# Second layer of a two-layer transformer kernel: a turn's order as one written list, scores one window ahead, turned rows kept from the prologue

## The chip, the cores and the metric

The kernel runs on one core of one Trainium2 chip. The metric is the device time of one execution in microseconds (us). In the rows PE is TensorE (PEld its weight loads), DVE is VectorE, ACT is ScalarE, POOL is GpSimd, SP is SyncE. PSUM has eight banks, which the program indexes as `ps[:, bank, :]`.

## What is computed

The input x is 8 batches of 512 rows of 128 numbers. Layer 0 is a causal attention with 16 heads plus a small feed-forward part. Layer 1, which the change touches, is, cut to what matters here:

```python
xn = layernorm(x)
# linear attention over Chebyshev features of degree 0..10
q, k, v = split(xn @ w_in.T)                  # 16 heads of 8
tq, tk = cheb(clip(q * s)), cheb(clip(k * s)) # T_{m+1} = 2 x T_m - T_{m-1}
cheb = (tq * beta) @ (tk^T @ v) @ w_out.T
# windows of 128 rows, 8 heads of 64
xr = rmsnorm(xn) * gamma_light                # rows scaled once more
o  = softmax(q' k'^T) v'   per window         # q', k', v' from xr
light = o @ wo_light
# routing: coordinate descent over 512 scores per batch, then top 256 / top 128
s = xn @ routing_token; 50 rounds; top_k
x = x + cheb + light + heavy(selected rows)   # heavy attention: last stage
```

## The kernel before, in words

`layer1` works batch by batch. Each engine has its own instruction stream, and all of them are written from the same plan: a list of steps (name, number). One call of `turn(i, plan, a)` issues one plan. In turn i the windows of batch i are attended (steps `scores`, `turned_scores`, `weigh`, `turn_out`, `project_out`, each for w = 0 to 3), the projections and the Chebyshev part of batch i+1 are made (the front pieces), and the rows of batch i+2 are normalised (`norm`). Turn -2 holds only `norm`; turn -1 only front, `norm` and routing; turns 0 to 6 all of it; turn 7 is a list of its own (`last_l1_plan`). Before the turns a prologue normalises every batch once, turns it with TensorE transposes and makes the routing scores.

What each step is, with the lines of the profile of the kernel before:

- `scores` w: TensorE makes the 8 heads' 128x128 scores (L1155) into banks 0 and 1; VectorE takes the maximum (L1416) and subtracts it (L1418) into `below`.
- `turned_scores` w: 8 TensorE transposes of `below` (L1163) back into banks 0 and 1; ScalarE's exponential into `PT` (L1279).
- `weigh` w: TensorE, `PT` by the values (L1172) into banks 2 and 3; VectorE divides by the row sums (L1426, L1428) into `o`.
- `turn_out` w: 4 TensorE transposes of `o` (L1178); ScalarE copies them to `oT` (L1283).
- `project_out` w: TensorE (L1184), then a VectorE addition into x (L1437).
- Front: `turn_xn` (L1085, copy by ScalarE L1233), `turn_xr` (L1089, L1236), `cheb_k/q/v` (L1095, L1091), `local_q` (L1099), `local_k` (L1101), `local_v` (L1103, VectorE copy L1371), `keys` and `queries` (squares on ScalarE L1211, products on VectorE L1358 and L1366), `sum_keys` (L1113), `kv` (about twenty small VectorE instructions, L1385 to L1404, the last of which releases `cheb_out`), `cheb_out` (L1131, copied by ScalarE L1257), `cheb_project` (L1137, VectorE addition L1409).
- Routing: pairs of `sum` on TensorE (L1195) and `cut` on VectorE (L1467), with a `rebase` of six small VectorE instructions after seven of them, up to turn 3; in turns 4 to 7 `pick` on VectorE (L1489, L1490).

Front pieces rotate through banks 4 to 6. Each engine executes its own stream in order, so a step that is not ready holds back everything behind it on that engine.

What sets the order: `l1_turn_plan` deals the front pieces (`FRONT`, weighted by `COST`) into the gaps between the window steps (`GAPS`), puts the VectorE-heavy steps of `BESIDE` next to them, and `over` spreads the routing slots evenly over the list. `scores` w+1 is issued after `turn_out` w and the pieces in its gap; on TensorE it waits for `oT_made`, because `turn_out` writes bank 0, which the scores use:

```python
def turn_bank(i):
    return 6 if i == B - 1 else 0
...
if i < B - 1 or n == 0:
    pe.wait_ge(oT_made, upto(b, T, n))
```

Of the kernel before, what the change touches and what calls it, by code (L numbers as in the profile page):

```python
# [841 lines left out]
FRONT = ([("turn_xn", 0), ("turn_xr", 0), ("cheb_k", 0), ("cheb_q", 0), ("cheb_v", 0)]  # L842
         + [("local_q", c) for c in range(4)] + [("local_k", 0), ("local_k", 1)] + [("sum_keys", t) for t in range(T)]
         + [("kv", 0), ("local_k", 2), ("kv", 1), ("local_k", 3), ("kv", 2)] + [("local_v", c) for c in range(3)] + [("cheb_out", n) for n in range(3)] + [("local_v", 3)]
         + [("cheb_project", r) for r in range(4)])
COST = {"sum_keys": 0.75, "cheb_project": 0.5, "kv": 0}
# [2 lines left out]
BESIDE = {(0, "turned_scores"): [("keys", 0)], (0, "weigh"): [("keys", 1)], (0, "turn_out"): [("keys", 2), ("queries", 0)],
          (1, "scores"): [("keys", 3), ("queries", 1)], (1, "turned_scores"): [("keys", 4), ("queries", 2)],  # L850
          (1, "weigh"): [("queries", 3)], (1, "turn_out"): [("queries", 4)],
          (3, "scores"): [("norm", 0)], (3, "turn_out"): [("norm", 1)]}
# [9 lines left out]
def l1_turn_plan(windows, front, norm, i):  # L862

    pieces = list(FRONT) if front else []
    each = sum(COST.get(name, 1) for name, _ in FRONT) / (T * sum(GAPS.values()))
    steps, due, done = [], 0, 0  # L870
    for w in range(T):
        for name, gap in GAPS.items():
            if windows and name == "project_out" and w < T - 1:
                steps.append(("scores", w + 1))
            if windows and (name, w) not in steps:
                steps.append((name, w))
            due += gap * each
            beside = [step for step in BESIDE.get((w, name), ()) if (norm if step[0] == "norm" else front)]
            while pieces and done < due - 1e-6:
                steps.append(pieces.pop(0))  # L880
                done += COST.get(steps[-1][0], 1)
                steps.extend(beside[:1])
                beside = beside[1:]
            steps.extend(beside)
    if i < -1:
        return steps
    return over(steps, routing_slots(i), steps.index(("cheb_out", 0)) if i < CUT_TURNS else len(steps))
# [974 lines left out]
```

## Time and profile before

| | us |
|---|---|
| median of 3 runs (lowest, highest) | 1082.75 (1081.99, 1086.28) |
| the profiled execution | 1079.15 |
| its span | 1077.6 |
| TensorE busy | 949.0 (88%) |
| VectorE busy | 761.3 (71%) |
| ScalarE busy | 470.8 (44%) |
| mean granted TensorE clock, share of full | 0.964 |

The second layer's prologue starts at about 440 us of the span, turn -1 at 457, turn 0 at 492, turn 7 at 868, and the heavy stage at 913. Turns 0 to 6 take 52 to 56 us each. In a timeline row the columns are: start, duration (of the group), engine, line, operation, tile written and tiles read, shape, count, and in brackets the idle time before it with what ended it. TensorE records two matmuls for an fp32 matmul and one for a transpose, so the 8 heads of `scores` or `weigh` show as x16. The duration of a matmul group runs until its results are out; two groups' starts tell how fast TensorE takes them.

### The profile page before, as it was taken

How to read it: one execution, taken by the hardware profiler on the slowest of the kernel's cores; microseconds unless marked ns; L12 is line 12 of the kernel's file. 1: busy time of each engine (PE TensorE's matmuls, PEld its weight loads, DVE VectorE, ACT ScalarE, POOL GpSimd, SP SyncE). 2: the span in 40 equal slices, each digit the busy share in tenths (PEclk: the TensorE clock that was granted, in tenths of full speed). 3: DMA queues.
4: the chain of work that ended last, by engine and by line, in shares of the span. 5: the costliest groups of instructions: out<-in, count | busy, mean ns of one | idle time of the engine just before them, and what ended most of it. 6: DMA issues, size and time to landing. Idle time of an engine off the chain costs nothing. (4 is left out here: it accounts for less than half of the span.)

```text
span 1077.6 us, 20865 instructions
## 1 busy us (share of the span) xinstructions
PE 949.0 (88%) x7827; PEld 646.6 (60%) x7882; DVE 761.3 (71%) x2139; ACT 470.8 (44%) x829; POOL 45.8 (4%) x60
## 2 busy tenths in 40 slices
PE   4489999999999998779898989898989885899996
PEld 2345555565555654347585757574757575788885
DVE  5687878888787869675666666668788764566653
ACT  2057676666657666445252525251525111223231
POOL 8000101010000000000000000000000000000000
PEclk9899999999999999899999999998999886899999
DMA  5452314122222300000000000000000000000000
GB/s 138 95 128 47 68 40 64 43 51 62 47 50 44 72 9 2 3 3 1 1 1 2 2 2 1 2 3 2 1 2 2 2 1 1 1 21 11 21 11 20
DMA packets 34933, 28.86 MB, mean 27 GB/s; under 512 B 5264, under 2 KB 33648, under 8 KB 34832
## 3 DMA queue, kind: packets, MB, share of 16 engines
q1 hardware_dynamic: 34832, 27.52, 11.7%
q8 instruction: 63, 1.03, 0.4%
q14 instruction: 38, 0.31, 0.1%
HBM read 18.10 MB, written 8.45 MB: 25 GB/s over the span
## 5 line engine op out<-in xcount | busy, mean ns | idle before, releaser
L670 DVE TENSOR_REDUCE l_mx<-ps 128x1 f32<-128x512 f32 (+3 forms) x352 | 213.9, 636 | 59.4 <-PE ps L459 57.8
L558 ACT ACTIVATE l_PT<-ps 128x512 f32<-128x512 f32 x320 | 185.1, 596 | 107.0 <-PE ps L483 105.8
L455 PE MATMUL ps<-l_kS,l_qS 128*128 128x256 bf16 (+3 forms) x489 | 119.0, 302 | 8.8 <-DVE l_mx L670 8.6
L479 PE MATMUL ps<-l_qS,l_kS 128*128 128x128 bf16 (+3 forms) x480 | 109.3, 294 | 1.3 <-DMA l_qS<-l_mT 1.3
L459 PE MATMUL ps<-maskb,identb 128*128 128x128 bf16 (+2 forms) x352 | 86.6, 246 | 10.3 <-DMA l_kS<-by_feature 8.1
L455 PEld LDWEIGHTS ps<-l_kS,l_qS 128*128 128x128 bf16 x512 | 45.9, 98 | 79.8 <-DVE l_mx L670 44.8
L497 PE MATMUL ps<-l_PT,l_va 128*32 128x512 f32 (+3 forms) x1024 | 88.7, 442 | 0.2 <-ACT l_PT L558 0.2
L483 PE MATMUL ps<-maskb,identb 128*128 128x256 bf16 (+1 forms) x320 | 80.5, 251 | 2.9 <-DMA l_qS<-l_mT 1.0
L1172 PEld LDWEIGHTS ps<-l_lv,l_PT 128*128 128x128 f32 x512 | 64.1, 200 | 20.5 <-issue 15.1
L1172 PE MATMUL ps<-l_lv,l_PT 128*128 128x65 f32 x512 | 65.4, 283 | 5.7 <-issue 3.7
L1279 ACT ACTIVATE l_PT<-ps 128x1024 f32<-128x1024 f32 x32 | 32.7, 1023 | 75.3 <-PE ps L1163 75.3
L479 PEld LDWEIGHTS ps<-l_qS,l_kS 128*128 128x128 bf16 x512 | 44.2, 99 | 31.2 <-DMA l_qS<-l_mT 2.9
L1283 ACT COPY l_oT<-ps 128x512 f32<-128x512 f32 x32 | 18.7, 584 | 91.0 <-PE ps L1178 91.0
L1416 DVE TENSOR_REDUCE l_mx<-ps 128x8 f32<-128x1024 f32 x32 | 39.1, 1223 | 20.7 <-PE ps L1155 19.8
L1371 DVE COPY l_lv<-ps 128x512 f32<-128x512 f32 x32 | 21.8, 681 | 39.5 <-PE ps L1103 39.0
L497 PEld LDWEIGHTS ps<-l_PT,l_va 128*32 128x32 f32 x1024 | 23.4, 108 | 32.8 <-issue 30.9
L1155 PEld LDWEIGHTS ps<-l_lk,l_lq 64*128 64x128 f32 x512 | 32.6, 196 | 15.4 <-ACT l_oT L1283 10.1
L1163 PEld LDWEIGHTS ps<-ident,l_below 128*128 128x128 f32 x256 | 29.9, 147 | 19.1 <-DVE l_below L1418 11.7
L1184 PE MATMUL ps<-wol,l_oT 128*128 128x128 f32 x256 | 38.9, 299 | 2.7 <-ACT l_oT L1283 2.7
L1103 PE MATMUL ps<-wkvl,l_xlT 128*128 128x512 f32 x64 | 35.5, 638 | 6.4 <-ACT l_ob L1257 6.2
L1178 PE MATMUL ps<-ident,l_o 128*128 128x128 f32 x128 | 22.4, 302 | 20.8 <-DVE l_o L1428 20.2
L1418 DVE TENSOR_TENSOR l_below<-ps,l_mx 128x1024 f32<-128x1024 f32 x32 | 39.2, 1224 | 1.1
...
## 6 DMA issues: line engine op xcount, KB each, us to landing
...
```

What stands on the lines that cost most here:

```text
L455: pe.matmul(ps[:, bank, x * N:(x + 1) * N], lhsT=q[:, h, qt * P:(qt + 1) * P], rhs=k[:, h, 0:N], start=x == 0, stop=False)
L459: pe.matmul(diagonals, lhsT=g.identb[:], rhs=g.maskb[:, 0:1, :].to_broadcast([P, X, P]), start=False, stop=True).then_inc(scored, 1)
L479: pe.matmul(ps[:, bank, c:c + N], lhsT=kS[a][:, h, kt * P:(kt + 1) * P], rhs=qS[a][:, h, kt * P:S], start=c == 0, stop=False)
L483: pe.matmul(diagonals, lhsT=g.identb[:], rhs=g.maskb[:, 1:2, :].to_broadcast([P, len(blocks), P]), start=False, stop=True).then_inc(st_mad ...
L497: ins = pe.matmul(ps[32 * hh:32 * hh + 32, BANK_O, kt * P:S], lhsT=va[a][:, kt, 4 * grp + hh, :], rhs=PT[:, u % PT_SLOTS, c:c + (T - kt) * ...
L558: act.activation(PT[:, n % PT_SLOTS, :], ps[:, BANK_S + (b * N_EXP + n) % SLOTS, :], ACT.Exp).then_inc(exped, 1)
L670: dve.tensor_reduce(mx[:, grp % 2, qt, heads[0]:heads[-1] + 1], ps[:, BANKS_MAX[(b * N_MAX + n) % 3], 0:len(heads) * (qt + 1) * P].rearran ...
L1103: ins = pe.matmul(full, lhsT=xlT[:, tok], rhs=g.wkvl[:, 512:1024], start=True, stop=True)
L1172: ins = pe.matmul(ps[:, 2 + par, c * (HDL + 1):(c + 1) * (HDL + 1)], lhsT=PT[:, par, c * P:(c + 1) * P], rhs=lv[a][:, n, h, :], start=True ...
L1184: ins = pe.matmul(out, lhsT=oT[:, c, :], rhs=g.wol[:, c, :], start=c == 0, stop=c == 3)
L1416: link(dve.tensor_reduce(mx[:], scores, AX.X, ALU.max))
L1418: dve.tensor_tensor(below[:].rearrange("p b c k -> p (b c) k"), scores, mx[:].rearrange("p (h a) -> p h a", a=1).to_broadcast([P, HL, P]), ...
```

## The change

1. A turn's order is one written list, `TURN_ORDER`, which is filtered for turns -2 and -1. `FRONT`, which sets the rotation of the banks, is read from it. `GAPS`, `COST` and `BESIDE` go. The routing slots are spread over the list by `over` as before.
2. `turn_out` writes bank 2 in turns 0 to 6 instead of bank 0, and `scores` waits for `exped` (the exponential of the window before) instead of `oT_made`; in the list `scores` w+1 stands right behind `weigh` w.
3. The turned normalised rows which the prologue makes for the routing scores are kept (`xnT_all`, in the memory of `xr`) and are the operand of `cheb_k/q/v`. `turn_xn`, its ScalarE copy and the tiles `xn` and `xnT` go. `norm` makes the rows `xr_now` in one step from x with a combined scale. The copy of `xr_now` to its place (`keep`) now stands in the next turn, after the three projections that read the old contents of that place.

```diff
-FRONT = ([("turn_xn", 0), ("turn_xr", 0), ("cheb_k", 0), ("cheb_q", 0), ("cheb_v", 0)]
...
-GAPS = {"scores": 4, "turned_scores": 3, "weigh": 2, "turn_out": 2, "project_out": 0.4}
...
+TURN_ORDER = [(name, int(n)) for name, n in (step.split(".") for step in """
+    scores.0 cheb_v.0 cheb_k.0 cheb_q.0 turn_xr.0 keys.0 turned_scores.0 queries.0 keys.1 local_k.0 local_q.0 keys.2
...
+    project_out.1 turned_scores.2 kv.0 local_v.0 kv.1 local_v.1 weigh.2 scores.3 local_v.2 local_k.2 turn_out.2 kv.2
+    local_k.3 turned_scores.3 project_out.2 cheb_out.0 cheb_out.1 cheb_out.2 keep.0 weigh.3 cheb_project.0 cheb_project.1
...
+    steps = [step for step in TURN_ORDER if (windows if step[0] in OF_WINDOWS else norm if step[0] == "norm" else front)]
+    return over(steps, routing_slots(i), steps.index(CUTS_END) if i < CUT_TURNS else len(steps)) if i >= -1 else steps
...
-        xnT_all = [tq[:, 1 + b, :] for b in range(B)]
+        xnT_all = [g.xnT_all[:, b * T * (D + 1):b * T * (D + 1) + S] for b in range(B)]
...
-            bank_of[name, n] = 4 + turning
+            bank_of[name, n] = 4 + turning if (name, n) in opens else bank_of[name, 0]
...
         def turn_bank(i):
-            return 6 if i == B - 1 else 0
+            return 6 if i == B - 1 else 2
...
-                    if name == "turn_xn":
-                        pe.wait_ge(xn_made, upto(b, 1, 1))
-                        for t in range(T):
-                            ins = pe.transpose(ps[:, bank, t * P:(t + 1) * P], xn[:, t, :], g.ident[:])
...
-                        pe.wait_ge(xnT_made, upto(b, 1, 1))
                         for t in range(T):
-                            ins = pe.matmul(ps[:, bank, t * P:(t + 1) * P], lhsT=xnT[:, t * P:(t + 1) * P],
+                            ins = pe.matmul(ps[:, bank, t * P:(t + 1) * P], lhsT=xnT_all[b][:, t * P:(t + 1) * P],
...
                         if i < B - 1 or n == 0:
-                            pe.wait_ge(oT_made, upto(b, T, n))
+                            pe.wait_ge(exped, upto(b, T, n))
...
-                            ins = dve.tensor_scalar(xr_now[:, t, :], xn[:, t, :], scale[:, 2, t:t + 1], None, ALU.mult)
+                            ins = dve.tensor_scalar(xr_now[:, t, :], g.xs[:, bass.ds(b * T + t, 1), :], scale[:, 0, t:t + 1],
+                                                    scale[:, 1, t:t + 1], ALU.subtract, ALU.mult)
                         ins.then_inc(xr_made, 1)
+                    elif name == "keep":
                         dve.wait_ge(xr_made, upto(b, 1, 1))
+                        dve.wait_ge(k_proj, upto(b, 1, 1))
+                        dve.wait_ge(q_proj, upto(b, 1, 1))
+                        dve.wait_ge(v_proj, upto(b, 1, 1))
                         link(dve.tensor_copy(g.xr[:, bass.ds(b * T, T), 0:D], xr_now[:]))
```

How the order moves is shown at three places. Line numbers of the changed kernel differ: L1128 is `scores`, L1136 `turned_scores`, L1145 `weigh`, L1151 `turn_out`, L1157 `project_out`, L1104 `cheb_out`, L1110 `cheb_project`, L1076 `local_v`, L1073 `local_k`, L1168 `sum`.

First, TensorE at the tail of turn 0, from `weigh` 2 to `weigh` 3, before:

```order
L1172 MATMUL ps<-l_lv,l_PT 128x65 x8
L1103 MATMUL ps<-wkvl,l_xlT 128x512
L1178 MATMUL ps<-ident,l_o 128x128 x4
L1103 MATMUL ps<-wkvl,l_xlT 128x512
L1155 MATMUL ps<-l_lk,l_lq 128x128 x8
L1195 MATMUL ps<-l_part,l_kblk 128x1
L1184 MATMUL ps<-wol,l_oT 128x128 x4
L1131 MATMUL ps<-l_tq,l_kvd 32x512 x32
L1163 MATMUL ps<-ident,l_below 128x128 x8
L1131 MATMUL ps<-l_tq,l_kvd 32x512 x12
L1103 MATMUL ps<-wkvl,l_xlT 128x512
L1172 MATMUL ps<-l_lv,l_PT 128x65 x8
```

And in the changed kernel, the same stretch of turn 0 on TensorE:

```order
L1145 MATMUL ps<-l_lv,l_PT 128x65 x8
L1168 MATMUL ps<-l_part,l_kblk 128x1
L1128 MATMUL ps<-l_lk,l_lq 128x128 x8
L1076 MATMUL ps<-wkvl,l_xlT 128x512
L1073 MATMUL ps<-l_xlT,wkvl 128x512
L1151 MATMUL ps<-ident,l_o 128x128 x4
L1073 MATMUL ps<-l_xlT,wkvl 128x512
L1136 MATMUL ps<-ident,l_below 128x128 x8
L1168 MATMUL ps<-l_part,l_kblk 128x1
L1157 MATMUL ps<-wol,l_oT 128x128 x4
L1104 MATMUL ps<-l_tq,l_kvd 32x512 x44
L1145 MATMUL ps<-l_lv,l_PT 128x65 x8
```

Between `weigh` 2 and `turn_out` 2 stood one `local_v`; now `scores` 3, a `local_v` and a `local_k` stand there. `turned_scores` 3 stood inside `cheb_out` and stands before it; the `local_v` behind `cheb_out` has gone further back.

Second, TensorE at the start of turn 0, before:

```order
L1155 MATMUL ps<-l_lk,l_lq 128x128 x8
L1085 MATMUL ps<-ident,l_xn 128x128 x4
L1089 MATMUL ps<-ident,l_xr_now 128x128 x4
L1195 MATMUL ps<-l_part,l_kblk 128x1
L1095 MATMUL ps<-wt,l_xnT 128x128 x4
L1163 MATMUL ps<-ident,l_below 128x128 x8
L1091 MATMUL ps<-l_xnT,wt 128x512
```

And in the changed kernel, TensorE at the start of turn 0:

```order
L1128 MATMUL ps<-l_lk,l_lq 128x128 x8
L1066 MATMUL ps<-wt,kept_x 128x128 x8
L1168 MATMUL ps<-l_part,l_kblk 128x1
L1063 MATMUL ps<-kept_x,wt 128x512
L1061 MATMUL ps<-ident,l_xr_now 128x128 x4
L1136 MATMUL ps<-ident,l_below 128x128 x8
```

The four transposes of `turn_xn` are gone, and the three projections stand at once behind `scores` 0.

Third, VectorE in turn 5, from the `local_v` copy before `weigh` 2 to what follows the subtraction of `scores` 3, before:

```order
L1371 COPY l_lv<-ps 128x8x64
L1426 RECIPROCAL l_rsum<-ps 128x8
L1428 TENSOR_TENSOR l_o<-ps,l_rsum 128x4x64 x2
L1371 COPY l_lv<-ps 128x8x64 x2
L1416 TENSOR_REDUCE l_mx<-ps 128x8
L1418 TENSOR_TENSOR l_below<-ps,l_mx 128x1024
L1489 MAX l_top<-l_work 16x8
L1490 MATCH_REPLACE l_work<-l_top,l_work 16x512
```

And in the changed kernel (L1338 the `local_v` copy, L1393 and L1395 `weigh`, L1383 and L1385 `scores`, L1456 and L1457 `pick`, L1362 and after `kv` 2):

```order
L1338 COPY l_lv<-ps 128x8x64
L1393 RECIPROCAL l_rsum<-ps 128x8
L1395 TENSOR_TENSOR l_o<-ps,l_rsum 128x4x64 x2
L1456 MAX l_top<-l_work 16x8
L1457 MATCH_REPLACE l_work<-l_top,l_work 16x512
L1383 TENSOR_REDUCE l_mx<-ps 128x8
L1385 TENSOR_TENSOR l_below<-ps,l_mx 128x1024
L1338 COPY l_lv<-ps 128x8x64
L1362 TENSOR_TENSOR l_kvx<-l_kvT 128x32
```

Here `kv` 2 has moved from ahead of `weigh` 2 to behind `scores` 3, and a `pick` stands between `weigh` 2 and `scores` 3.

## Rows read from the trace of the kernel before

**Rows 1.** Windows: turn -1, then turns 0 to 6; duration, busy by engine, clock.

```profile
457.13:493.22 36.09, 28.84 (x230) 16.43 (x229) 22.85 (x79) 14.65 (x28) 0.00 (x0) 0.95 0.01 2
493.22:546.51 53.29, 48.75 (x435) 35.37 (x433) 34.74 (x101) 20.46 (x35) 0.00 (x0) 1.00 0.00 1
546.51:599.13 52.62, 48.74 (x436) 35.90 (x434) 34.30 (x97) 20.27 (x34) 0.00 (x0) 1.00 0.00 1
599.13:652.27 53.14, 48.56 (x434) 35.50 (x432) 34.83 (x101) 20.38 (x35) 0.00 (x0) 1.00 0.01 2
652.27:708.13 55.86, 50.89 (x434) 35.81 (x433) 34.75 (x99) 20.37 (x35) 0.00 (x0) 0.97 0.00 1
708.13:763.59 55.46, 49.11 (x413) 33.71 (x411) 43.04 (x95) 19.95 (x33) 0.00 (x0) 0.94 0.01 3
763.59:815.94 52.35, 46.88 (x413) 32.32 (x411) 42.98 (x95) 19.97 (x33) 0.00 (x0) 1.00 0.00 1
815.94:868.10 52.16, 46.62 (x381) 31.78 (x380) 40.22 (x84) 19.97 (x33) 0.00 (x0) 0.93 0.01 1
```

**Rows 2.** Timeline of PE: single waits in turns 0, 3 and 4.

```profile
532.48 2.34 PE L1131 MATMUL ps<-l_tq,l_kvd 32*32 32x512 f32 x64 [1.67 <-DVE l_low L1467]
...
692.47 3.14 PE L1131 MATMUL ps<-l_tq,l_kvd 32*32 32x512 f32 x64 [2.45 <-DVE l_low L1477]
...
743.70 1.12 PE L1178 MATMUL ps<-ident,l_o 128*128 128x128 f32 x4 [4.21 <-DVE l_o L1428]
```

**Rows 3.** Timeline of PE: the tail of turn 5.

```profile
798.28 0.66 PE L1178 MATMUL ps<-ident,l_o 128*128 128x128 f32 x4 [2.72 <-DVE l_o L1428]
...
801.90 2.35 PE L1131 MATMUL ps<-l_tq,l_kvd 32*32 32x512 f32 x64
804.18 1.09 PE L1163 MATMUL ps<-ident,l_below 128*128 128x128 f32 x8
...
807.10 1.12 PE L1103 MATMUL ps<-wkvl,l_xlT 128*128 128x512 f32 x2 [0.79 <-ACT l_ob L1257]
808.07 1.90 PE L1172 MATMUL ps<-l_lv,l_PT 128*128 128x65 f32 x16
809.80 2.00 PE L1137 MATMUL ps<-wout,l_ob 128*128 128x128 f32 x16
811.64 0.60 PE L1178 MATMUL ps<-ident,l_o 128*128 128x128 f32 x4
...
813.86 1.06 PE L1184 MATMUL ps<-wol,l_oT 128*128 128x128 f32 x8
814.85 1.16 PE L1155 MATMUL ps<-l_lk,l_lq 64*128 64x128 f32 x16
```

**Rows 4.** Groups of DVE in turns 0 to 7: busy us and mean ns.

```profile
L1418 DVE TENSOR_TENSOR l_below<-ps,l_mx 128x1024 f32<-128x1024 f32 x32 | 39.2, 1224 | 1.1
L1428 DVE TENSOR_TENSOR l_o<-ps,l_rsum 128x256 f32<-128x256 f32 x62 | 23.4, 419 | 1.1
L1358 DVE SCALAR_TENSOR_TENSOR l_tk<-l_tk 128x512 f32<-128x512 f32 x35 | 23.4, 684 | 0.3
L1489 DVE MAX8 l_top<-l_work 8x8 f32<-8x512 f32 (+1 forms) x31 | 20.8, 672 | 0.1
```

**Rows 5.** Timeline of DVE in turn 5: `kv` 2 begins, the `local_v` copy follows.

```profile
794.83 0.19 DVE L1395 TENSOR_TENSOR l_kvx<-l_kvT 128x32 f32<-128x32 f32 x1
...
796.66 0.65 DVE L1371 COPY l_lv<-ps 128x512 f32<-128x512 f32 x1
```

**Rows 6.** Timeline: `turn_xn` starts turn -1, and starts turn 0.

```profile
459.88 0.63 PE L1085 MATMUL ps<-ident,l_xn 128*128 128x128 f32 x4 [2.75 <-DVE l_xn L1332]
...
493.22 0.65 PE L1085 MATMUL ps<-ident,l_xn 128*128 128x128 f32 x4
493.71 0.60 PE L1089 MATMUL ps<-ident,l_xr_now 128*128 128x128 f32 x4
```

**Rows 7.** Windows at the lower clock in turns 3, 4 and 6.

```profile
693.90:697.20 3.30, 3.30 (x40) 1.57 (x8) 0.00 (x0) 0.00 (x0) 0.00 (x0) 0.50 0.02 5
...
741.70:748.40 6.70, 4.70 (x22) 3.04 (x22) 3.13 (x8) 0.59 (x1) 0.00 (x0) 0.50 0.00 0
...
837.30:844.00 6.70, 6.35 (x36) 4.48 (x36) 5.33 (x9) 0.59 (x1) 0.00 (x0) 0.50 0.00 1
```

More of the change, by code:

```diff
@@ L839, in over @@
     return spread if end < len(steps) else spread + [step for slot in slots[int(end * each):] for step in slot]
-FRONT = ([("turn_xn", 0), ("turn_xr", 0), ("cheb_k", 0), ("cheb_q", 0), ("cheb_v", 0)]
[L843 to L846, printed above, removed]
-GAPS = {"scores": 4, "turned_scores": 3, "weigh": 2, "turn_out": 2, "project_out": 0.4}
[L849 to L852, printed above, removed]
+TURN_ORDER = [(name, int(n)) for name, n in (step.split(".") for step in """
+    scores.0 cheb_v.0 cheb_k.0 cheb_q.0 turn_xr.0 keys.0 turned_scores.0 queries.0 keys.1 local_k.0 local_q.0 keys.2
+    keys.3 local_q.1 weigh.0 scores.1 turn_out.0 local_q.2 queries.1 local_q.3 keys.4 turned_scores.1 project_out.0
+    queries.2 local_k.1 queries.3 sum_keys.0 weigh.1 scores.2 sum_keys.1 turn_out.1 sum_keys.2 sum_keys.3 queries.4
+    project_out.1 turned_scores.2 kv.0 local_v.0 kv.1 local_v.1 weigh.2 scores.3 local_v.2 local_k.2 turn_out.2 kv.2
+    local_k.3 turned_scores.3 project_out.2 cheb_out.0 cheb_out.1 cheb_out.2 keep.0 weigh.3 cheb_project.0 cheb_project.1
+    cheb_project.2 local_v.3 turn_out.3 norm.0 cheb_project.3 project_out.3
+""".split())]
+OF_WINDOWS = ("scores", "turned_scores", "weigh", "turn_out", "project_out")
+FRONT = [step for step in TURN_ORDER if step[0] not in OF_WINDOWS + ("norm", "keep", "keys", "queries")]
+CUTS_END = ("cheb_out", 0)
 def l1_plan(windows, front, norm, i):
@@ L862, in l1_turn_plan @@
 def l1_turn_plan(windows, front, norm, i):
[L868 to L887, printed above, removed]
+    steps = [step for step in TURN_ORDER if (windows if step[0] in OF_WINDOWS else norm if step[0] == "norm" else front)]
+    return over(steps, routing_slots(i), steps.index(CUTS_END) if i < CUT_TURNS else len(steps)) if i >= -1 else steps
 def last_l1_plan():
@@ L994, in batch_of @@
         def batch_of(i, name):
-            return i + (2 if name == "norm" else 1 if name in DONE or name in ("keys", "queries", "kv") else 0)
+            return i + (2 if name == "norm" else 1 if name in DONE or name in ("keys", "queries", "kv", "keep") else 0)
         def score_banks(i, n):
@@ L1229, in turn @@
                             act.wait_ge(DONE[name], upto(b, PER.get(name, 1), n + 1))
-                    if name == "turn_xn":
-                        act.wait_ge(q_proj, upto(b, 1, 0))
-                        act.wait_ge(v_proj, upto(b, 1, 0))
-                        act.copy(xnT[:], full).then_inc(xnT_made, 1)
-                    elif name == "turn_xr":
+                    if name == "turn_xr":
                         act.wait_ge(lv_proj, upto(b, 4, 0))
+                        act.wait_ge(lk_proj, upto(b, 4, 0))
                         act.activation(xlT[:], full, ACT.Identity, bias=0.0, scale=g.gl[:]).then_inc(xlT_made, 1)
@@ L1315, in _ @@
             first(dve.tensor_copy(scale_all[:, :, 0, :], by_batch(mv_all[:, :, 0])))
-            first(dve.tensor_copy(scale_all[:, :, 1, :], by_batch(rstd)))
-            first(dve.tensor_scalar(scale_all[:, :, 2, :], by_batch(fine), float(D) ** 0.5, None, ALU.mult))
+            first(dve.scalar_tensor_tensor(scale_all[:, :, 1, :], by_batch(fine), float(D) ** 0.5, by_batch(rstd), ALU.mult, ALU.mult))
             dve.wait_ge(ones_set, 5)
```

27 lines of the change are left out of this document (10 added, 17 removed).

## Prediction, on record before the changed kernel ran

> **What bounds the kernel now.** I read the page first (TensorE busy most, VectorE next, ScalarE well under half), then the second layer cut into turns. In [rows 1] each of turns 0 to 6 lasts 52 to 56 us with TensorE busy 47 to 51 of them, VectorE 34 to 35 (in turns 4 to 6, with the picks, 40 to 43), ScalarE 20. So TensorE sets the pace, and a turn is its work plus the moments when its stream stands. Duration less PE busy, turn by turn, is 4.54, 3.88, 4.58, 4.97, 6.35, 5.47 and 5.54, together 35.3 us. The chain that ended last is of no use here, since it reaches back only into the heavy stage.
>
> Where those 35 us stand is read from the timeline of PE. The places repeat. At `turn_out` TensorE waits for `o`, which VectorE makes one short step after `weigh`: in the tails of the turns with picks that is 4.21 us in turn 4 [rows 2] and 2.72 in turn 5 [rows 3]. At `cheb_out` it waits for a routing step which VectorE has queued behind both passes over `scores` 3: 1.67 in turn 0, 2.45 in turn 3 [rows 2]. At the `local_v` behind `cheb_out` it waits 0.79 for ScalarE's copies [rows 3]. In each case the other engine isn't slow in total. Its step comes too soon behind its cause in TensorE's list.
>
> **The transposes that go.** `turn_xn` is issued 493.22, the next piece 493.71 [rows 6]: 0.49 us of TensorE, in turns -1 to 6, which is 8 x 0.49 = 3.9 us (with its own duration of 0.65 it would be 5.2). Nothing hides it, because TensorE is the bound. Its ScalarE copy goes too; with ScalarE busy 20 of 53 [rows 1] that is worth nothing by itself. VectorE loses one of two passes of `norm`, about 1 us of 34 to 43; I count this at nothing, as cover. The maxima, subtractions and products keep their number. `keep` is the same copy at another place. It waits for three projections issued some 40 us earlier in the list, so this added wait is over long before; behind it in VectorE's queue stands `weigh` 3, for which TensorE's `turn_out` 3 would wait. I take 0 (between 0 and, if it displaced a product-sized gap, 0.68 a turn [rows 4]).
>
> **The start of turn -1.** TensorE stands 2.75 us until VectorE has made `xn` [rows 6]. Now three projections from kept rows come first. They need nothing from `norm`; a piece of 512 columns goes through in 0.97 us (807.10 to 808.07 in [rows 3]), so they fill about 2.9 us and VectorE's single pass is then done. I take 2.8 us gained. The bounds are 0 (TensorE stands later in the turn for the routing steps instead: it idles 36.09 - 28.84 = 7.2 us there anyway [rows 1]) and 4.
>
> **The new order, walked.** I add the prices of the pieces on both engines from the end of `weigh` 2 on. TensorE [rows 3]: scores 1.1, a local piece 0.97, `turn_out` 0.5 to 0.6, `turned_scores` 1.1, `project_out` 0.99. VectorE: `weigh` 2 x 0.42 and its reciprocal, 1.0; scores 2 x 1.22 = 2.45; a pick 2 x 0.67 = 1.35; a product 0.68 [rows 4]; `local_v` copy 0.65; `kv` 2 796.66 - 794.83 = 1.83 [rows 5].
>
> - `turn_out` 2. TensorE's cover was one local piece (0.97) against VectorE's 1.0 plus its backlog. It is now 1.1 + 0.97 + 0.97 = 3.0. The 1.0 fits with 2 us to spare. For w = 0 the cover is `scores` 1 alone, 1.1 against 1.0; for w = 1 it is 1.1 plus a quarter of `sum_keys`; for w = 3 three `cheb_project` steps and a `local_v`. What is late next is `turned_scores` w+1, whose VectorE passes can now begin right after `weigh`.
> - `turned_scores` 3. TensorE arrives at 3.0 + 0.5 + 0.97 = 4.5. VectorE is done at 1.0 + 2.45 = 3.45 in a turn with cuts (no wait), at 1.0 + 1.35 + 2.45 = 4.8 in turn 5, where a pick stands between: 0.3, and 0.8 with the half microsecond by which VectorE comes late to `weigh` 2.
> - `cheb_out`. TensorE arrives at 4.5 + 1.1 + 1.0 = 6.6. `kv` 2 ends at 3.45 + 0.65 + 1.83 = 5.9 plus two small routing steps, each below a product's 0.68, so up to 7.3 (one more us in turns with a rebase there): a wait of 0 to 1.3, I take 0.8. In turn 4 a pick stands ahead of `kv` 2: 1.0 + 2.45 + 1.35 + 0.65 + 1.83 = 7.3 plus 0.6 of lateness; TensorE by then has stood 0.6 at `turn_out` 2 and 1.0 at `turned_scores` 3, and stands another 1.9.
> - The `local_v` behind `cheb_out` (0.79 in every turn): `weigh` 3, 1.73 [rows 3], now covers ScalarE's first copies. Gone.
> - The early part of the turn: `turned_scores` 0 has three projections and `turn_xr` in front (3.4 against VectorE's 2.45; 0.5 of wait in turns that follow a pick). `turned_scores` 1 has `turn_out` 0 and two local pieces against 1.0 + 2.45: even, 0.2.
>
> Walked through in this way, the waits that remain are about 1.5 us in each of turns 0 to 3, 4.2, 2.2 and 3.0 in turns 4, 5 and 6: 15.4. The walk leaves out small stops of 0.1 to 0.3 us, which the present turns also have. For them I add 0.65 a turn, 4.6: 20.0 against 35.3, 15.3 gained. The bounds are 25 (only the walk's waits in the pick turns remain) and the rival below.
>
> **The clock.** The granted clock is 0.5 in three stretches of turns 3, 4 and 6 [rows 7], that is 1.2 instead of 2.4 GHz. PE was busy 3.30, 4.70 and 6.35 us in them, half of which the higher level would save: 7.2 us. Two of them begin within the waits of 2.45 and 4.21 [rows 2]. But after the 2.72 of turn 5 [rows 3] the clock stayed at 1.00 [rows 1]. So shorter waits should give back some of the 7.2, with no certainty which; I take half, 3.6, between 0 and 7.2.
>
> The Trainium skill says (TensorE: Matmul & The Clock Gate, Part 1) that the throttled level is the default and that activity releases it. This speaks for a return of the whole 7.2 once the long waits are gone; turn 5 above speaks against reading it so simply. By that rule the time would be 3.6 us under mine.
>
> **Sum.** 3.9 + 2.8 + 15.3 + 3.6 = 25.6. The profiled execution took 1079.15 us, 1.6 more than its span, and 3.6 less than the median of the three runs (1082.75). 1079.15 - 25.6 = 1053.5, and on the median 1057.
>
> **Rivals.**
>
> 1. *VectorE's tail takes the place of the waits.* `kv` 2, which TensorE needs for `cheb_out`, used to stand ahead of `weigh` 2 and now stands behind `scores` 3. If VectorE reaches `weigh` 2 some 1.5 us later than I walked, `turned_scores` 3 and `cheb_out` are late by that in every turn. For it: VectorE is busy 43 of 52 to 55 in turns 4 and 5 [rows 1], and shorter turns leave it less slack. Against: in the first four it has 18 us free a turn. Price 7 x 1.5 = 10.5: 1067.
> 2. *The clock comes back whole and the list runs almost without stops.* 3.6 more from the clock and 5 of the 20 us: 1057 - 8.6 = 1048. For it: `scores` ahead removes the very waits that precede the lower clock. Against: the walk still has 2 us at `cheb_out` in turn 4.
> 3. *Slower.* One mechanism, the same tail gone over its edge: VectorE starts `weigh` 2 with a backlog of five products and a pick behind it, and `cheb_out` waits for all of it. To lose all that is gained the idle time has to rise from 35.3 / 7 = 5.0 to (35.3 + 3.9 + 2.8 + 3.6) / 7 = 6.5 us a turn, which needs VectorE some 5 us late at `weigh` 2. With 8 us a turn it gives 1057 + 7 x 8 - 20 = 1093. VectorE's free time in [rows 1] speaks against it.
> 4. *The reordering only moves waits*, and nothing but the transposes and the first start is gained: 1082.75 - 6.7 = 1076.
>
> **How the numbers follow.** Forecast 0.57, rival 1 0.21, rival 2 0.14, rival 4 0.05, rival 3 0.03. About 0.5% (5.4 us) is what a measurement of this kernel can tell from no change. Rivals 1, 2 and nearly all of 4 lie beyond it: faster 0.94, same 0.03, slower 0.03. The range reaches from 1045 (rival 2 with the larger price of the transposes) to 1070 (rival 1 with 3 us of lower clock on top).
>
> **What would show it.** No PE row for `turn_xn`; turn -1 begins at about 457 with the projections. Turns 0 to 3 last 50 us, turns 4 to 6 49 to 51. The waits of TensorE at `turn_out` 2 are under 1 us, the 0.79 behind `cheb_out` is gone, and the largest wait is at `cheb_out` for `kv` 2, about 2 us in turn 4. Turn 7 and the heavy stage keep their 45 and 164 us. The prediction is wrong if idle TensorE in turns 0 to 6 stays above 27 us, or if the lower clock takes more of the turns than before.

## The result, and the profile after

| | before | changed | ratio (95% interval) |
|---|---|---|---|
| first set, median (lowest, highest) | 1083.41 (1081.99, 1086.28) | 1045.49 (1042.24, 1047.03) | 0.9633 (0.9603 to 0.9664) |
| second set (e8) | 1087.43 (1085.86, 1088.29) | 1043.9 (1040.02, 1046.63) | 0.9609 (0.9586 to 0.9632) |
| third set (e12) | 1085.55 (1081.37, 1090.89) | 1042.65 (1040.84, 1045.77) | 0.9612 (0.9583 to 0.9640) |
| profiled execution, its span | 1079.15, 1077.6 | 1047.03, 1045.3 | |

The changed kernel is 38 to 44 us faster by the medians. The forecast was 26, and the ratio applied to the median of 1082.75 gives 1043, below the stated range.

Turns 0 to 6 of the changed kernel, from `scores` 0 of each turn to the next (windows; the columns are those of [rows 1]):

```profile
486.50:534.71 48.21, 47.42 (x430) 35.28 (x429) 34.70 (x102) 19.98 (x34) 0.00 (x0) 1.00 0.00 1
534.71:582.35 47.64, 47.41 (x431) 35.42 (x431) 33.34 (x94) 19.71 (x33) 0.00 (x0) 1.00 0.01 1
582.35:631.46 49.11, 47.26 (x429) 35.32 (x428) 33.69 (x98) 19.97 (x34) 0.00 (x0) 1.00 0.01 2
631.46:680.90 49.44, 47.72 (x430) 35.16 (x429) 33.82 (x96) 19.86 (x34) 0.00 (x0) 1.00 0.00 1
680.90:732.63 51.73, 47.43 (x407) 32.91 (x406) 41.22 (x90) 19.66 (x32) 0.00 (x0) 0.97 0.01 3
732.63:780.91 48.28, 45.37 (x408) 32.62 (x407) 41.75 (x91) 19.68 (x32) 0.00 (x0) 1.00 0.01 2
780.91:832.11 51.20, 47.02 (x408) 33.07 (x407) 42.83 (x90) 19.87 (x32) 0.00 (x0) 0.97 0.00 1
```

And turn 6 of the kernel before between the same two marks, since its window in [rows 1] ends before `scores` 0 of turn 7:

```profile
814.85:869.88 55.03, 49.49 (x411) 34.41 (x410) 42.06 (x88) 19.97 (x33) 0.00 (x0) 0.94 0.00 1
```

Duration less PE busy falls from 35.3 us in seven turns to 0.79 + 0.23 + 1.85 + 1.72 + 4.30 + 2.91 + 4.18 = 16.0. Busy PE falls as well, from 342.4 to 329.6. From `scores` 0 of turn 0 to that of turn 7 it is 377.75 before (492.13 to 869.88) and 345.61 after, 32.1 less.

The tail of turn 4 in the changed kernel, where the walk had put the largest wait (timeline of PE; L1151 `turn_out`, L1136 `turned_scores`, L1104 `cheb_out`):

```profile
713.58 0.66 PE L1151 MATMUL ps<-ident,l_o 128*128 128x128 f32 x4 [0.66 <-DVE l_o L1395]
...
715.97 1.09 PE L1136 MATMUL ps<-ident,l_below 128*128 128x128 f32 x8 [0.87 <-DVE l_below L1385]
...
720.13 4.69 PE L1104 MATMUL ps<-l_tq,l_kvd 32*32 32x512 f32 x79 [2.18 <-issue]
```

The same moment on VectorE: a pick (L1456, L1457) stands between the subtraction and `kv` 2 (L1362 to L1371), whose last instruction releases `cheb_out`.

```profile
714.69 1.23 DVE L1385 TENSOR_TENSOR l_below<-ps,l_mx 128x1024 f32<-128x1024 f32 x1
715.83 0.67 DVE L1456 MAX8 l_top<-l_work 16x8 f32<-16x512 f32 x1
...
719.27 0.55 DVE L1371 STREAM_TRANSPOSE l_kvd<-l_kvT 128x352 f32<-128x352 f32 x1
```

Forecast for this tail were 0.6, 1.0 and 1.9; the trace has 0.66, 0.87 and 2.18. The largest sums of TensorE's waits in turns 0 to 6 of the changed kernel follow (waits: who waited for whom, us in total, times, longest). The 14.3 us at `turn_out` of the kernel before (the first row, L1178 there) are 0.8.

```profile
PE ps L1178 <- DVE l_o L1428: 14.3, 14, 4.2
```

```profile
PE ps L1104 <- issue: 5.2, 4, 2.2
PE ps L1136 <- DVE l_below L1385: 3.8, 7, 1.2
...
PE ps L1151 <- DVE l_o L1395: 0.8, 2, 0.7
```

Turn -1 begins with the projections, which need nothing from `norm` (timeline of PE, against [rows 6]):

```profile
457.61 2.05 PE L1066 MATMUL ps<-wt,kept_x 128*128 128x128 f32 x16 [0.66 <-ACT l_lq L1192]
```

`scores` 0 of turn 0 is at 486.50 instead of 492.13. TensorE's last group of the prologue ends at 456.94 instead of 457.13, so turn -1 itself is 5.4 us shorter. Its windows, from that end to `scores` 0 of turn 0, before and then after:

```profile
457.13:492.13 35.00, 27.75 (x214) 15.46 (x214) 22.16 (x78) 14.65 (x28) 0.00 (x0) 0.95 0.01 2
```

```profile
456.94:486.50 29.56, 25.49 (x210) 14.07 (x209) 18.35 (x63) 14.03 (x27) 0.00 (x0) 1.00 0.01 3
```

The waits fall by 3.2 us (7.25 to 4.07) and PE busy by 2.3. Of the latter 0.5 is `turn_xn`. Another 1.7 is the clock: the kernel before has a stretch at the lower level there, with PE busy 3.40 us between 461.70 and 465.10, and the changed kernel has none. All nine profiles with the written list and kept rows repeat the turn without one. Of the traces in which TensorE waits 2.4 to 3.4 us at the start of the turn (see the experiments below), the kernel before, e1, e2 and e10 have the stretch and e3, with the shortest wait (2.40), does not.

The clock is the third difference. The changed kernel's stretches at the lower level (windows; two in turns 4 and 6, two in turn 7 and the start of the heavy stage):

```profile
721.30:724.50 3.20, 3.20 (x61) 1.23 (x54) 1.94 (x5) 0.00 (x0) 0.00 (x0) 0.50 0.02 5
820.30:823.50 3.20, 3.20 (x74) 1.53 (x55) 0.97 (x3) 0.00 (x0) 0.00 (x0) 0.50 0.00 0
837.30:857.60 20.30, 18.09 (x94) 16.35 (x95) 8.83 (x18) 3.58 (x4) 0.00 (x0) 0.50 0.00 1
868.10:891.80 23.70, 16.44 (x74) 14.92 (x75) 4.12 (x16) 1.25 (x4) 1.87 (x2) 0.50 0.00 1
```

In turns 0 to 6 PE was busy 6.4 us at 1.2 GHz against 14.35 in [rows 7]. After `scores` 0 of turn 7, where no instruction has changed, this execution takes 213.2 us, the kernel before 207.7, and the same changed kernel in its two later profiles 207.9. The long stretch in turn 7 is thus a draw of this execution and not of the change. Without it the span is 1038.3 (e8) and 1039.2 (e12).

### The profile page after: what moved, and what is told of

Read it like the earlier page. It is cut to its first block and busy times, and to the rows that moved or that the text cites. A ratio compares the mean times of both kernels' runs of the same rounds, so it can differ in the third digit from the quotient of the medians.

```text
span 1045.3 us, 20843 instructions
## 1 busy us (share of the span) xinstructions
PE 945.7 (90%) x7850; PEld 648.3 (62%) x7850; DVE 753.5 (72%) x2106; ACT 467.3 (45%) x821; POOL 45.8 (4%) x60
## 3 DMA queue, kind: packets, MB, share of 16 engines
q1 hardware_dynamic: 34832, 27.52, 11.6%
## 5 line engine op out<-in xcount | busy, mean ns | idle before, releaser
L455 PE MATMUL ps<-l_kS,l_qS 128*128 128x256 bf16 (+3 forms) x512 | 127.6, 305 | 14.3 <-DVE l_mx L670 8.7
L479 PE MATMUL ps<-l_qS,l_kS 128*128 128x384 bf16 (+3 forms) x512 | 121.3, 299 | 1.7 <-DMA l_qS<-l_mT 1.7
L1145 PEld LDWEIGHTS ps<-l_lv,l_PT 128*128 128x128 f32 x512 | 65.4, 205 | 20.0 <-issue 17.2
L1145 PE MATMUL ps<-l_lv,l_PT 128*128 128x65 f32 x512 | 67.6, 289 | 2.3 <-issue 1.2
L1393 DVE RECIPROCAL l_rsum<-ps 128x8 f32<-128x8 f32 x32 | 6.6, 206 | 54.6 <-PE ps L1145 34.5
L1383 DVE TENSOR_REDUCE l_mx<-ps 128x8 f32<-128x1024 f32 x32 | 39.1, 1222 | 8.8 <-PE ps L1128 7.5
L1157 PE MATMUL ps<-wol,l_oT 128*128 128x128 f32 x256 | 38.6, 297 | 3.4 <-ACT l_oT L1253 3.4
L1136 PE MATMUL ps<-ident,l_below 128*128 128x128 f32 x256 | 35.8, 285 | 6.2 <-DVE l_below L1385 5.7
L1136 PEld LDWEIGHTS ps<-ident,l_below 128*128 128x128 f32 x256 | 30.0, 147 | 17.7 <-DVE l_below L1385 16.8
L1385 DVE TENSOR_TENSOR l_below<-ps,l_mx 128x1024 f32<-128x1024 f32 x32 | 39.2, 1224 | 1.1
L459 PEld LDWEIGHTS ps<-maskb,identb 128*128 128x128 bf16 x352 | 34.9, 99 | 6.8 <-issue 5.4
L1222 ACT COPY l_lk<-ps 128x512 f32<-128x512 f32 x32 | 18.7, 585 | 45.3 <-PE ps L1073 45.1
```

The costliest lines, as they stand in the source:

```text
L455: pe.matmul(ps[:, bank, x * N:(x + 1) * N], lhsT=q[:, h, qt * P:(qt + 1) * P], rhs=k[:, h, 0:N], start=x == 0, stop=False)
L459: pe.matmul(diagonals, lhsT=g.identb[:], rhs=g.maskb[:, 0:1, :].to_broadcast([P, X, P]), start=False, stop=True).then_inc(scored, 1)
L479: pe.matmul(ps[:, bank, c:c + N], lhsT=kS[a][:, h, kt * P:(kt + 1) * P], rhs=qS[a][:, h, kt * P:S], start=c == 0, stop=False)
L1136: ins = pe.transpose(ps[:, score_banks(i, n) + par, c * P:(c + 1) * P], below[:, par, c, :], g.ident[:])
L1145: ins = pe.matmul(ps[:, 2 + par, c * (HDL + 1):(c + 1) * (HDL + 1)], lhsT=PT[:, par, c * P:(c + 1) * P], rhs=lv[a][:, n, h, :], start=True ...
L1157: ins = pe.matmul(out, lhsT=oT[:, c, :], rhs=g.wol[:, c, :], start=c == 0, stop=c == 3)
```

## The experiments

All ratios are to the kernel before, timed beside each. The last two columns are of one profiled execution: the length of turns 0 to 6, and idle, which is their duration less PE busy. e8 is the second set above; its profile has 345.7 and 16.0.

| | what | median | ratio (interval) | turns 0 to 6 | idle |
|---|---|---|---|---|---|
| before | | 1083 to 1087 | 1 | 377.8 | 35.3 |
| e1 | kept rows alone | 1088.1 | 1.0013 (0.9980 to 1.0046) | 391.7 | 40.0 |
| e2 | scores ahead alone | 1076.3 | 0.9919 (0.9884 to 0.9954) | 369.9 | 34.6 |
| e3 | both, generated order | 1074.4 | 0.9891 (0.9818 to 0.9964) | 375.3 | 37.6 |
| e4 | changed, scores behind again | 1086.5 | 0.9990 (0.9951 to 1.0029) | 381.8 | 39.3 |
| e5 | e4 with its stops filled | 1070.1 | 0.9845 (0.9806 to 0.9883) | 373.6 | 20.4 |
| e6 | changed, turn 7 filled | 1044.3 | 0.9608 (0.9580 to 0.9637) | 344.1 | 15.9 |
| e7 | changed, `kv` 2 earlier | 1051.3 | 0.9678 (0.9660 to 0.9696) | 351.6 | 20.1 |
| e9 | changed, picks behind `kv` 2 | 1036.4 | 0.9543 (0.9515 to 0.9571) | 337.7 | 11.7 |
| e10 | list and scores ahead, old `norm` | 1054.4 | 0.9697 (0.9664 to 0.9729) | 350.0 | 16.6 |
| e11 | changed, `turn_xr` twice | 1046.0 | 0.9633 (0.9603 to 0.9663) | 344.7 | 15.1 |
| e12 | changed, third time | 1042.7 | 0.9612 (0.9583 to 0.9640) | 345.9 | 16.1 |

**e1, e2, e3: the parts in the generated order.** e1 takes part 3 alone, e2 part 2 alone, e3 both.

```diff
 # e1, against the changed kernel: the old tables and generator, and
-            return 6 if i == B - 1 else 2      # turn_bank
+            return 6 if i == B - 1 else 0
-                            pe.wait_ge(exped, upto(b, T, n))
+                            pe.wait_ge(oT_made, upto(b, T, n))
 # e2 (against before) and e3 (e1 with this): the reverse of these two lines, and in the generator
-            if windows and name == "project_out" and w < T - 1:
+            if windows and name == "turn_out" and w < T - 1:
                 steps.append(("scores", w + 1))
```

> Part 3 of the change alone (kept rows, no turn_xn, norm in one pass), with the old generated order and scores still waiting for the turned output. Theory A (a removed transpose is worth its 0.49 us of TensorE, and turn -1 starts 2.8 us earlier): 6 to 8 us less than before, about 1076. Theory B (each stop of TensorE also costs a hidden tail of about 0.12 us, and the copy of the turned rows stood ahead of the projections on the path of turn -1): 9 to 12 us less, about 1073, with turn -1 shorter by 5.

> Part 2 alone: turn_out in bank 2, scores w+1 right behind weigh w and waiting only for the exponential, in the old generated order with turn_xn. The waits of TensorE at turn_out (14.3 us in turns 0 to 6) lose 1.1 us each in the three windows where scores now stands between. Theory A: 8 to 12 us less, about 1073. Theory C (the order of the whole list matters, scores ahead alone only moves the wait to turned_scores and cheb_out, since VectorE passes over the scores earlier and kv later): 0 to 5 us less, about 1080.

> Parts 2 and 3 together in the old generated order, without the written list. If the parts add: the gains of the two single ones summed, 1063 to 1070. What is left to the changed kernel (1045) is what the written list is worth: 18 to 25 us by theory C, under 15 by theory A.

e1 gained nothing. Both theories missed it. It does not test the kept rows by themselves, since the generator deals the pieces by their number and taking `turn_xn` out shifts all the others: in turn 1 a part of `cheb_out` and a `local_v` stood between `turned_scores` 3 and `weigh` 3, and now only the `local_v` does. So `weigh` (L1167 there) now waits 11.6 us for the exponential, where the kernel before waited 1.1, and the waits at `turn_out` are still there. The waits of TensorE in turns 0 to 6 of e1:

```profile
PE ps L1173 <- DVE l_o L1417: 15.0, 18, 4.1
PE ps L1167 <- ACT l_PT L1271: 11.6, 13, 1.7
```

And the clock: its turn 3 has a granted clock of 0.89 and lasts 60.88, and no turn is at 1.00 (0.94 to 0.97 in the others). This profile is the slowest of its ten runs, 1093.49 against a median of 1088.1, and its clock may be worse than usual. Window of turn 3 of e1:

```profile
659.82:720.70 60.88, 54.91 (x430) 38.95 (x429) 33.97 (x95) 19.98 (x34) 0.00 (x0) 0.89 0.00 1
```

e2 is 0.8% down. The median fell by 9.7 us, theory A's size, but not by its mechanism. The idle time hardly fell (34.6), as theory C had it: the waits at `turn_out` halved, to 7.0, and as much came back at `sum` (4.5 against 0.3), at the local pieces and at `project_out`. In the profile 7.1 of the 7.8 us gained in the turns are busy time. About 5.5 of these are the clock, with one stretch at the lower level (PE busy 3.4 us) where the kernel before has three (14.35). e3 is e2 within its interval; the parts did not add to 1063 to 1070. From e3 to the changed kernel it is another 2.6 to 2.8% (28 to 30 us), more than the 18 to 25 of theory C. So about 30 us of the gain are the written list's, but only together with scores ahead, as e4 shows.

**e4 and e5: scores behind again, and the stops filled.** e4 is the list with `turn_out` w right behind `weigh` w and `scores` w+1 after it. e5 is e4 with useless work in the three stops.

```diff
 # e4
-    keys.3 local_q.1 weigh.0 scores.1 turn_out.0 local_q.2 ...
+    keys.3 local_q.1 weigh.0 turn_out.0 scores.1 local_q.2 ...   # likewise for 1 and 2
 # e5, behind weigh w, turns 0 to 6, w < 3: the scores of window w once more, which nobody reads
+                            for h in range(HL):
+                                ...
+                                pe.matmul(ps[:, par, c * P:(c + 1) * P], lhsT=lq[a][rows, c, tok], rhs=lk[a][rows, c, tok],
+                                          start=True, stop=True)
```

> The changed kernel with one thing undone: in the list turn_out w stands right behind weigh w again and scores w+1 behind it (bank 2 and the wait for the exponential stay). TensorE then stands about 1.1 us for VectorE's division three times in each of seven turns. Theory A (a stop costs what is seen of it): 7 x 3 x 1.1 = 23 us more than the changed kernel, about 1068, and duration less busy per turn up by 3.3 us with busy unchanged. Theory B (a stop also hides a tail of about 0.12 us in the busy time): 25 us more, and PE busy per turn up by 0.3 to 0.4 us. Theory D (later waits shrink by what the earlier ones took, since VectorE gets its time there): only 8 to 15 us more.

> The kernel of e4 (turn_out right behind weigh), with work that nobody reads in the three stops: between weigh w and turn_out w, for w = 0 to 2 in turns 0 to 6, TensorE makes the scores of window w once more (8 products of 128x128, 1.1 us) into banks 0 and 1, which are free there. Nothing becomes ready earlier, and TensorE gets 23 us more work. Theory A (idle time and only that is what a stop costs): the same time as e4, about 1086, or more. Theory E (the stops also bring the granted clock down, and the turn's length repeats the place of the fall): the low stretches of turns 0 to 6 (9 in e4) go to 3 or fewer and the kernel is 8 to 14 us faster than e4, 1072 to 1078, although it does more.

The idle time of e4 is 39.3 against 16.0, 23.3 more, theory A's 23. That the number fits so exactly is partly luck: the waits at `turn_out` rose by 28.1 (28.9 against 0.8), and the other waits shrank by 5, less than the 8 to 15 of theory D. The turns are 36.2 us longer, and the whole kernel is back at the time before. The other 12.8 us are busy time, and 11.9 of them are the clock (seven stretches more, half of 3.4 us each). That leaves about 0.9 us for 21 stops more, 0.04 each: theory B's hidden tail of 0.12 is not borne out. Nine stretches of 3.4 us are at 1.2 GHz in turns 0 to 6, and seven of them repeat, one in each turn, 54.6 us apart (windows of e4, four of the seven):

```profile
526.20:529.40 3.20, 3.20 (x21) 2.52 (x20) 0.96 (x4) 0.73 (x2) 0.00 (x0) 0.51 0.03 5
580.80:584.00 3.20, 3.20 (x15) 1.94 (x14) 1.85 (x2) 0.12 (x1) 0.00 (x0) 0.51 0.00 0
635.40:638.60 3.20, 3.20 (x19) 2.36 (x19) 0.97 (x1) 0.58 (x1) 0.00 (x0) 0.51 0.00 0
690.00:693.20 3.20, 3.20 (x19) 2.34 (x19) 0.95 (x1) 0.59 (x1) 0.00 (x0) 0.51 0.00 0
```

What TensorE did before the second of these falls (timeline of PE): `weigh` 2, a routing product, 0.92 us of standing, and the transposes of `turn_out` 2 with `scores` 3 right behind. All seven begin around `turn_out` 2, and the stops ahead of it are 0.92, 0.92, 1.52, 1.09, 3.66, 2.17 and 3.67 us.

```profile
578.39 0.33 PE L1168 MATMUL ps<-l_part,l_kblk 128*128 128x1 f32 x2
579.65 0.65 PE L1151 MATMUL ps<-ident,l_o 128*128 128x128 f32 x4 [0.92 <-DVE l_o L1395]
580.23 1.84 PE L1128 MATMUL ps<-l_lk,l_lq 64*128 64x128 f32 x16
```

e5 decides. It does 21 x 1.1 = 23 us more TensorE work than e4 and nothing in it becomes ready earlier, yet it is 16 us faster (1070.1), 2 us beyond theory E's range. One stretch at the lower level is left in turns 0 to 6, in turn 4. Its turns 0 to 3 are all at a granted clock of 1.00 (turn 0):

```profile
487.42:540.22 52.80, 51.00 (x478) 38.42 (x477) 34.96 (x102) 19.95 (x34) 0.00 (x0) 1.00 0.00 1
```

So "a stop costs what is seen of it" fell; what the stops cost besides is mostly the clock. In the two profiles only 8.2 of the 16 us lie in the turns: idle falls by 18.9 and busy rises by 10.7, although 23 us of work were added. From turn 7 on it is 4.5 (208.0 against 212.5, with less of the lower level in the last 20 us of the heavy stage) and ahead of turn 0 it is 2.9. Both are places where the two kernels are the same, so these 7.4 us are not shown to be the filling's.

**e6: turn 7 filled.** Products of 128x512 into bank 7, in turn 7 only.

```diff
+                    for _ in range(FILL.get((name, n), 0) if i == B - 1 else 0):
+                        pe.matmul(ps[:, 7, :], lhsT=g.wql[:, 0:P], rhs=xlT[:], start=True, stop=True)
```

> The changed kernel with work that nobody reads in turn 7: products of 128x512 into bank 7, two behind scores 1, one behind turned_scores 0, four behind turned_scores 3 and four at the end of turn 7, where TensorE stands 1.9, 1.2, 4.7 and 4.7 us. Theory E: the clock stays high from 837 on, of the 44 us at the lower level in turn 7 and at the start of the heavy stage most goes, 6 to 12 us less than the changed kernel: 1034 to 1040. Theory A: nothing gained, and 0 to 4 us lost where the filling is longer than the stop: 1046 to 1050.

The clock did rise: 0.84 against 0.70 in the 52.8 us of e8 from the same mark on. The time of the kernel did not move (0.9608 and 0.9609 side by side). Windows of turn 7 in e6 and then in e8:

```profile
832.20:885.00 52.80, 42.20 (x258) 32.17 (x258) 27.68 (x57) 6.43 (x8) 1.87 (x2) 0.84 0.00 1
```

```profile
830.40:883.20 52.80, 35.41 (x231) 31.36 (x231) 27.75 (x57) 6.44 (x8) 1.87 (x2) 0.70 0.00 1
```

This does not mean that the clock was worth nothing there. `weigh` 2 comes 19.9 us after `scores` 0 of turn 7 in e6 and 24.1 after it in e8, and the turn's last addition into x comes after 40.2 and 45.1: TensorE and all behind it run 4.9 us ahead. The last four useless products take 4.2 of that back. They run from 872.18 to 877.20, at the lower clock, and the first instruction of the heavy stage, which sets `hv_v` to 1 on GpSimd, begins 0.26 us behind their end (timelines of e6 and then of e8):

```profile
870.31 2.08 PE L1158 MATMUL ps<-wol,l_oT 128*128 128x128 f32 x8 [0.68 <-ACT l_oT L1256]
872.18 5.02 PE L1179 MATMUL ps<-l_xlT,wql 128*128 128x512 f32 x8
...
877.46 1.87 POOL L1560 MEMSET hv_v<- 128x1040 f32 x2 [431.51 <-POOLq L883]
```

```profile
873.39 2.07 PE L1157 MATMUL ps<-wol,l_oT 128*128 128x128 f32 x8 [0.68 <-ACT l_oT L1253]
...
876.29 1.87 POOL L1557 MEMSET hv_v<- 128x1040 f32 x2 [433.67 <-POOLq L882]
```

From the start of the last `project_out` to that instruction it is 2.9 us in e8, in the changed kernel, and in e9, e11 and e12, and 7.15 in e6. So theory E was right about the clock, and of its 6 to 12 us 4.9 were there until filling was put where the next stage waited for it. The last 0.6 is lost in the heavy stage. No run has the first seven products without the last four.

**e7 and e9: which of VectorE's steps is late for `cheb_out`.** e7 moves `kv` 2 ahead of `weigh` 2. e9 leaves the list alone and moves the picks of turns 4 to 6 that stand between `turned_scores` 2 and `kv` 2 behind `kv` 2.

```diff
 # e7
-    ... kv.1 local_v.1 weigh.2 scores.3 local_v.2 local_k.2 turn_out.2 kv.2
+    ... kv.1 local_v.1 kv.2 weigh.2 scores.3 local_v.2 local_k.2 turn_out.2
 # e9
+    if i >= CUT_TURNS:
+        first, last = steps.index(("turned_scores", 2)), steps.index(("kv", 2)) + 1
+        held = [step for step in steps[first:last] if step[0] == "pick"]
+        steps = steps[:first] + [step for step in steps[first:last] if step[0] != "pick"] + held + steps[last:]
```

> The changed kernel with kv 2 one place before weigh 2 in the list instead of behind turn_out 2. The waits at cheb_out (2.1 us in turns 4 and 6, 0.6 to 1.0 in turns 2, 3 and 5) go. Theory F (VectorE has the time, the order in its queue alone makes the wait): 3 to 6 us less than the changed kernel, as turn_out 2 has 3 us of cover. Theory G (VectorE is the bound of this stretch): the 1.83 us of kv 2 then delay o and turned_scores 3 by as much, and the time is within 2 us of the changed kernel.

> The changed kernel; in turns 4 to 6 the picks that stood between turned_scores 2 and kv 2 in the list stand behind kv 2. Theory H (in the tail of those turns TensorE stands only because a pick, 1.35 us, is ahead of kv on VectorE's queue): the waits at turned_scores 3 and cheb_out (0.9 + 2.1, 1.2 + 0.7, 0.9 + 2.2 us in turns 4, 5, 6) fall to under 1 us a turn, the picks disappear under cheb_out and weigh 3, and the time is 4 to 7 us less than that of the changed kernel beside it, about 1038. Theory G (VectorE is the bound of the whole turn with picks): the waits come back at weigh 3, turn_out 3 or at the next turned_scores 0, and the time is within 2 us.

e7 is 7 us slower than the changed kernel, worse than even theory G allowed (2 us). The turns are 5.8 us longer than in e8: 4.1 of idle, and 1.7 of one more stretch at the lower clock. The wait at `cheb_out` went and came back larger at `turned_scores` and `turn_out` (waits of e7; 3.8 and 0.8 before the move):

```profile
PE ps L1136 <- DVE l_below L1385: 9.1, 11, 2.4
PE ps L1151 <- DVE l_o L1395: 6.6, 4, 2.5
```

e9 is 6.3 us faster than e12 beside it (1036.35 against 1042.65; ratios 0.9543 and 0.9612, whose intervals don't touch), as theory H had it, and the fastest kernel here. Turns 4, 5 and 6 of e9 (windows) are at 1.00 throughout and their idle time is 2.70, 1.64 and 2.80:

```profile
680.80:729.75 48.95, 46.25 (x414) 33.02 (x415) 41.67 (x91) 19.57 (x32) 0.00 (x0) 1.00 0.01 3
729.75:776.09 46.34, 44.70 (x404) 32.20 (x401) 41.30 (x91) 19.68 (x32) 0.00 (x0) 1.00 0.00 1
776.09:824.08 47.99, 45.19 (x408) 32.65 (x407) 42.83 (x90) 19.77 (x32) 0.00 (x0) 1.00 0.01 1
```

The idle time fell by 4.4 us, and the two low stretches of turns 4 and 6 are gone, which is another 3.4. Theory G got a little: 2.5 us of waits for VectorE's addition came up at `weigh`, where there were 0.2. VectorE had the time (42 busy of 49), but not in that place of its queue.

**e8 and e12: the changed kernel again; e10: without the kept rows; e11: the price of a transpose.** e10 is the kernel before with the list (its first steps `scores.0 turn_xn.0 turn_xr.0 cheb_v.0 ...`, `norm` in two steps) and bank 2 with the wait for the exponential. e11:

```diff
-                        for t in range(T):
+                        for t in list(range(T)) * 2:
                             ins = pe.transpose(ps[:, bank, t * P:(t + 1) * P], xr_now[:, t, :], g.ident[:])
```

> The changed kernel once more, unedited, beside the three others. All theories: a ratio to before of 0.96 to 0.967. Theory E also expects that the low stretches of turns 0 to 6 are few again (0 to 3), and that its time spreads less than that of the kernel before, whose 25 runs beside the first experiments went from 1080 to 1094.

> The changed kernel, unedited, as the measure for e9, e10 and e11 on the same chip. All theories: 1040 to 1047, ratio to before 0.96 to 0.967, and in turns 0 to 6 durations within 0.1 us of its earlier profiles except where a low stretch falls in them.

> Parts 1 and 2 without part 3: the written list and scores ahead, with turn_xn, its ScalarE copy and the norm in two passes as before (turn_xn and turn_xr stand together at the start of the turn). Theory A: 8 x 0.49 us of transposes, and 5 us at the start of turn -1, dearer than the changed kernel: about 1053. Theory I (the kept rows are worth little, as e1 alone was within 2 us of before): 0 to 4 us dearer, 1044 to 1048. Theory E adds: if the turns come to last about 50 us without repeating the fall of the clock, no more than that.

> The changed kernel with turn_xr done twice (four more transposes a turn into the same bank, in 8 turns; nothing waits on them longer). It prices TensorE work of the kind that turn_xn was: 0.44 to 0.49 us start to start, 8 times: 3.5 to 3.9 us more if TensorE is the bound in every turn (theory A), 1.5 to 2 us if the waits of turns 4 to 6 absorb it (theory G).

e8 and e12 repeat the idle time of every turn to 0.2 us, and its duration to within 0.2 (0.1 was expected). Both have two low stretches in turns 0 to 6. That the changed kernel's time spreads less, as theory E had it, is not shown: e8's four runs spread over 6.6 us, the seven of the kernel before beside them over 2.4.

e10 is 11.7 us dearer than e12 by the medians and 0.85% by the ratios, 9.2 us; theory A had 9. In the profiles its turns sum to 4.1 more and its turn -1, measured as above, takes 34.3 instead of 29.6. Together that is 8.9, of which 1.7 is the low stretch of turn -1. So the kept rows are worth 9 us with the written list, while e1, with the generated order, hid them. e11 is 3.4 us dearer, theory A's 3.5; its turns 0, 1 and 3 are 0.41, 0.39 and 0.31 longer. (The sum of its turns is below e12's since its profile has none of the two low stretches.) The difference is at the edge of what six runs resolve.

## Why the prediction was wrong

The direction was right, and so were the mechanism and the places of the largest waits; the size was too small. Two steps of the sum failed: the allowance of 4.6 us for small stops, and TensorE's busy time, which was held constant but for transposes and clock and fell by 5.4 us more. A third, smaller one is the clock of turn -1. By the steps:

1. *Transposes, 3.9.* Right. e11 measured 3.4 for the same amount, at the edge of its resolution.
2. *Start of turn -1, 2.8 (3.3 with its transpose).* The wait was about right: the idle time of the turn fell by 3.2. The turn became 5.4 shorter because 1.7 us of clock came back in it, which belongs to step 6.
3. *The walk, 15.4 us of waits remaining.* The sum is right, 16.0, and partly by luck: the first four turns have 4.6 against 6.0, and the pick turns 4.30, 2.91 and 4.18 against 4.2, 2.2 and 3.0, so misses of 1.4 and 2.0 us largely cancel. In turn 4 the sum as written (7.3 plus 0.6 of lateness) gives no wait at `cheb_out`. The 0.6, 1.0 and 1.9 follow only if VectorE reaches `weigh` 2 2.6 us late; in the trace it is 2.7 late (709.85 and 712.54), but the prediction doesn't derive it.
4. *"For them I add 0.65 a turn, 4.6".* This failed. The small stops of 0.1 to 0.3 us went with the large ones. Together with point 3 this gives 19.4 gained where the sum had 15.3.
5. *TensorE's busy time, held constant but for transposes and clock.* This failed too, and it was never stated as a term. Busy fell by 12.8: 3.4 transposes, 4.0 clock, and 5.4 that the sum did not have. At a clock of 1.00 on both sides, turns 0 to 2 have 48.75, 48.74 and 48.56 less 0.49 for `turn_xn` [rows 1] against 47.42, 47.41 and 47.26: 0.8 us a turn. It goes with the written list: turn 0 of e10 has 47.91 less 0.49, which is 47.42 too, and e3, with kept rows in the generated order, has 48.24. A hidden tail at each stop was the first idea, since a group that runs into the next is left before its duration ends (2.00 us long, next group after 1.84 [rows 3]) and TensorE stood 7 times in turn 0 before and once after. e4 speaks against it: with 5 stops in turn 0 and 4.32 us of idle it has 50.83 busy, which is 47.4 without its two low stretches. Why TensorE's groups take less in the written order stays open.
6. *Clock, 3.6.* In turns 0 to 6 of the two profiles it is right (half of 14.35 less half of 6.4 is 4.0). It left out turn -1, whose granted clock in [rows 1] is 0.95: 1.7 us. One reading behind it is wrong. Of the stretches in [rows 7], the one of turn 3 begins at about 693.9, 1.4 us behind the end of the wait of 2.45 (692.47) and not within it. Those of turns 4 and 6 do begin within waits, of 4.21 and 1.69 us.

On the later profiles (span 1039) this explains the difference: 25.6, and 2.1 in turn -1 (1.7 clock, 0.4 waits), 4.1 of small stops, 5.4 of busy time and 0.4 of clock make 37.6, against 1077.6 - 1039.2 = 38.4. The profiled execution of the kernel before was a fortunate one: 1079.15 is below the lowest of the 25 runs timed beside e1 to e4 (1080.48 to 1094.43). It doesn't explain the miss, because 38.4 between the profiles is about the gain on the medians (38 to 44).

Of the rivals, the second (clock back, hardly a stop) came nearest with 1048; its premise of nearly no waits in turns 0 and 1 held, and two stretches of lower clock stayed. Rival 1 did not occur, though e7 and e9 show that its place, VectorE's queue in the tail, was the right one to fear. The clock did not come back whole: 4.0 of the 7.2 us in turns 0 to 6, besides the 1.7 of turn -1.
